# Row maxima in 64x64 TensorE tiles, 64 queries of two heads to a row block, in an attention and expert block

## The diff under test

A block of maxima is now 64 queries of two heads (on the 128 partitions) for each of two row groups, where it was 128 queries of one head. The blocks of the diagonal are filled to 64 keys exactly: in each chunk four diagonal steps fill 512 columns of two banks and one fills 256. The 512 keys of the chunk before take one step per 64 queries. Every matmul of maxima and scores covers 64 rows by 64 columns of the array, so a step has four (maxima) or two (scores) for each it had before, or two. PM holds one spot per partial maximum with no ring, the maxima of a job lie in one 128x128 block, which is turned by one transpose, and the four placing DMAs move 128-byte pieces. The mask is one matmul per quarter instead of two. The orders of all engines and the banks are new.

```diff
-FILLS = [[
-    ([(0, 0, 1), (1, 1, 1), (2, 2, 1), (3, 3, 1)], True, (0, 16, 8)),
-    ([(2, 0, 2), (3, 0, 2)], False, (17, 8, 1)),
-    ([(1, 0, 1), (3, 2, 1)], False, (9, PILE * HEAD_SPOTS, 18)),
...
+def shared(short, long):
+    return [(short, 0, short + 1), (long, 0, long + 1)], HALF, (region(long) * SPOTS - short - 1, 8)
+DIAGONALS = [
+    ([(3, 0, 4)], 4 * HALF, (region(3) * SPOTS, 1)),
+    shared(2, 4),
+    shared(1, 5),
+    shared(0, 6),
+    ([(7, 0, 8)], CHUNK, (region(7) * SPOTS, 1)),
+]
+BEFORE = [([(row, -8, 8)], CHUNK, ((region(row) * SPOTS + (3 if row < CQ or row == 7 else 7)), 1)) for row in range(ROWS_OF_CHUNK)]
+FILLS = [DIAGONALS, BEFORE + DIAGONALS]
...
 # VectorE, maxima
-                    v_.tensor_reduce(spots, two_banks(step).rearrange("p h (a s n) -> p h a s n", a=2, n=P), AX.X, ALU.max
+                    v_.tensor_reduce(maxima, two_banks(step)[:, :, 0:spots * wide_].rearrange("p h (s n) -> p h s n", n=wide_), AX.X, ALU.max
...
 # TensorE, maxima
-                        for half in range(2):
-                            for h in range(PILE):
...
-                                t_.matmul(keys, SHOW_TO[half][rows], HIDE[rows].unsqueeze(1).broadcast_to([ROWS, CQ, ROWS]),
+                        for h, a, rows, half in quarters:
+                            bank_ = bank(step, h)[half].rearrange("p (s k) -> p s k", k=HALF)
+                            hidden_ = bank_[:, ends_at[0] - 1:ends_at[-1]:max(ends_at[-1] - ends_at[0], 1)]
+                            t_.matmul(hidden_, SHOW[rows], HIDE[rows].unsqueeze(1).broadcast_to([ROWS, len(parts), ROWS]),
+                                      start=True, stop=False, skip_group_check=True)
...
+                        for h, a, rows, half in quarters:
+                            mm = t_.matmul(bank(step, h)[half, (end - count) * HALF:end * HALF],
+                                           QS[rows, grp * PAIRS_OF_HEADS + a, tokens:tokens + HALF],
+                                           KS[rows, grp, keys:keys + count * HALF],
...
 # TensorE, scores
-                        mm = t_.matmul(bank(step)[:, at:at + width], KS[rows, grp, (b * QT + kb) * P:(b * QT + kb + 1) * P],
-                                       QS[rows, grp * PAIRS_OF_HEADS + j // PILE, last - width:last], start=True, stop=True)
+                        for half in range(2):
+                            keys = (b * QT + kb) * P + half * HALF
+                            mm = t_.matmul(bank(step)[half * HALF:(half + 1) * HALF, at:at + width], KS[rows, grp, keys:keys + HALF],
+                                           QS[rows, grp * PAIRS_OF_HEADS + j // PILE, last - width:last], start=True, stop=True)
...
 # SyncE, maxima turned and placed
-                    sp.dma_start_transpose(MT[:, n % 2], MPW[:, n % 2].rearrange("p i n -> p (i n)")).then_inc(m_turned[n % 2], 16)
+                    sp.dma_start_transpose(MT[:, n % 2:n % 2 + 1], MPW[:, n % 2]).then_inc(m_turned[n % 2], 16)
...
-                            sp.dma_start(QS[row:row + 1, pairs, tokens],
+                            sp.dma_start(QS[row:row + 2, grp * PAIRS_OF_HEADS + a, tokens],
+                                         MT[lines, n % 2, a * HALF:(a + 1) * HALF]).then_inc(m_rows[n % 2], 16)
...
```

More of the change, by code:

```diff
@@ L55, with region @@
 JOBS = [(b, c, g) for b in range(BATCH) for c in range(CHUNKS) for g in range(KVH)]
+HALF = P // 2
+ROWS_OF_CHUNK = 2 * CQ
 SPOTS = 8
-HEAD_SPOTS = QT * SPOTS
-FILLS = [[
-    ([(0, 0, 1), (1, 1, 1), (2, 2, 1), (3, 3, 1)], True, (0, 16, 8)),
-    ([(2, 0, 2), (3, 0, 2)], False, (17, 8, 1)),
-    ([(1, 0, 1), (3, 2, 1)], False, (9, PILE * HEAD_SPOTS, 18)),
[L67 to L90, removed]
+LINES = ROWS_OF_CHUNK * PILE * 2
+LOW, HIGH = CQ, ROWS_OF_CHUNK - CQ
+def region(row):
+    return 2 * row + 1 if row < CQ else 2 * (ROWS_OF_CHUNK - 1 - row)
+def shared(short, long):
[9 more added lines that the diff above has]
+FILLS = [DIAGONALS, BEFORE + DIAGONALS]
+MAXIMA = [(o, f, *fill) for o, (_, c, _) in enumerate(JOBS) for f, fill in enumerate(FILLS[c])]
+M_DONE = [max(at for at, m in enumerate(MAXIMA) if m[0] == o) + 1 for o in range(len(JOBS))]
+OUT_TILES = list(range(TILES))
+JOBS_BEFORE = [max(o for o, (b, c, _) in enumerate(JOBS) if (b, c) == (t // QT, t % QT // CQ)) + 1 for t in OUT_TILES]
 DIAGONAL = 3
@@ L114 @@
     PE=(
[L115 to L119, removed]
@@ L120 @@
-        "mvssmeaEmssvmsseearyssmssvssssmvEEssmssvsmssvssmssvmsemssssvmsmeEvsmssvmssEeassvvssssssEyeassssvvsss"
-        "sEysssssseyassssvvssssarvvsssssseEyssssvvvvrErEayaaayayyyy"),
-    ACT=(
[L123 to L127, removed]
+        "pxPxxxjjjjxxxjmjmmjxmmjxmxJmmxJmmmxJxmmJxmsmJxmsmmsssJmssmJmsssmxssmssmssmsssvmssssvmsssmsvmmJmmsssv"
@@ new lines @@
+        "msssmvvssmmssrssmvsmssssmssmsvmsssmvmsssrrssmmssvmssvsmssvssmvmssmsvssmvmsmssvmsssvmsmssmssmsssmsvmm"
+        "sssvsssmvmsmsssmrssmssmvmssmssvmsmssvmsmssvsssssssvvsssssssvmvssmvsmssrsssmmsrsmsssvmmsssvmsssvsmmss"
+        "vssmmssvssmvmsmssmsvssmsvmsssmvsmssvmsssmvssmssmrssssmvssmvmmssssrvsssssvmssvvmssmeasssrresssasmssss"
+        "EEssmemsvmssssvmsmsvvmssEessmvvmssmssmsrreEyssmssaymmssEyaemsssvssmvmmssyaEssmyssmmvvemssssvmmssvsss"
+        "mvmssemssEaareevmsssyssssmvmssssEEssvmssssvmssvmsmssvemssmvmssvssmsseEvvssmEaeEssvssssssryEeassssvvs"
@@ new lines @@
+        "sssyssssssyaessssssvvvssvssssssEyaeEassssvvvvErryayaaayyyy"),
+    ACT=(
+        "xNxNxNlxlzNjjxzzlNlxjNjjNxNzlxjjzzxzxlzJjxzJzxlJlxJzszxJxsssslssJJssxsssssssssslssssssssvlJssssssvss"
+        "sssssssssslsssssvsssssslsssssssvssssssssssssssssssssslssssssvsssssslsssssssssssssssssssvssssssssssGs"
+        "ssssssssssssssslsssvssssssssssssssssssssssvssssssssssssssvsssssssvssesssaessasssssssssesssssvsssessv"
+        "ssssessssassaessssssssassssesssssssssvssseasaeessssssssssssssssssssssssvsssseesssseassssssssasssesss"
+        "ssssssssassssvesssssssssasessassvaaaa"),
@@ L128 @@
     DVE=(
-        "nWzzpnnPzjnzjjjjjjmmmmmjMmmmmmmmmmMmmmmMmmmMmmmmmmmmmmmmmMmmmrmbmmmmmrrbmbmmmMmmmmmmmmmmmmmmmMmmmmmm"
-        "rmbmmmmMgmmmrrbmbmMmmmmmMmmmmmmmMmmmmmMmmmmmmrmrbbmGmmerMbmEemrEmbemmmmEemmmrebEymmrebmyymMmEmmmEyme"
-        "mmymmmmmEmemMeerbymmEmEmmmmemmEmmMeEeEyeEyeyrbErerbEbyEyyyyyy"),
+        "nWnzzpzznPjjnjjmjjmmjmmmMjmmmmmmmMmmmmmMmmmmmmmmMmmmmmmmmMmrmbmmmmmmmrrbbmmmmmMmmmmmmmmmmmmMmmmmrmmm"
+        "bmmmmmmMgmmmrbmmrbmMmmmMmmmmmmMmmmmmMmmmmmrmbmmmrGbmmmeMrrbbemEEmmmemmmEmemmmrrbbEyemymmMEymemmmyEmy"
@@ L132 @@
+        "mmmemmmmmErMebeemymmEEmmmmmmmmEeemMEeErybEeyyeyEEeErbrbyyyyyy"),
     POOL=(
-        "nnnjnjlljjlljRjllMjljqlMsMlssqMqslssssMqlssqslqsslsMsqlssMssMsslqslMMsssMcMscsssscsMsEssEssEsEssMEss"
-        "EsEMEEssEsMEEsssEEEE"),
+        "nnnjjllnjjlljjRljMljllMqqlMsqssslMqsslsMsqsslsssssMqlqssMsllsMssqsMMsslMssMscccssssMsEssEssEssEMEssE"
+        "sMsEsssEEMEEEssEsEEE"),
     SP=(
-        "kkkkktkuktkutkutuktukkktutuktukttukccucttuutwuwwwwtuwytyuwwwtyyuwyywyyywwwwyyywyyyy"),
+        "kkkkktkukktutukktuktuktuktuktuttkukcccutututuwwwwwtuyywyytuwwwtuyyywywywwwwwyyyyyyy"),
@@ L144 @@
 BANKS = (
[L145 to L151, removed]
+    "01-23140231014556201624506702560427670460136451036512035162350162503215071340753401-523402-532057324"
+    "03725--7015347031405370127051-20175-0237542306524035-2537-012750421-045-10356-0256-24056245064526-04"
+    "623-2360235601530156153-615301-50317-05634-3540167--013456720-345-70345673046730645-63501-5071-03517"
+    "-0135270123-5713457-3417-35671-3467-13674-6127046172307234-0264501-234560247--4162017456720345160325"
+    "41063715035612-5132-150723045--402613402136701426701356075124507642-052340123501235--013456-1305-065"
+    "1-305610753043750246324670-246017423-60142-630-13640-12046-20460742307--712405172-073425103405712--3"
+    "5701273450172310457-1-03-2450673240524367----0213010234010")
 FILLED = dict(range=1, turned=1, project=1, projected=1, maxima=2, scores=1, product=1, untwisted=1, experts=1, factors=1, flat=1, output=1)
@@ L204, in build @@
         IDF = sb("IDF", [P, P])
-        MASKS = sb("MASKS", [P, ROWS + 2 * P], BF16)
-        HIDE = MASKS[:, 0:ROWS]
-        SHOW_TO = [MASKS[:, ROWS + a * P:ROWS + (a + 1) * P] for a in range(2)]
+        MASKS = sb("MASKS", [P, 2 * ROWS], BF16)
+        HIDE, SHOW = MASKS[:, 0:ROWS], MASKS[:, ROWS:2 * ROWS]
         ONE = sb("ONE", [1, P])
@@ L213, in build @@
         QS, KS = STACKS[:, 0:QH // PILE, :], STACKS[:, QH // PILE:SLABS // PILE, :]
[L214 to L217, removed]
+        MX = sb("MX", [P, 2, PILE, ROWS_OF_CHUNK])
+        MPW = sb("MPW", [P, 2, P], F16)
+        MP = MPW[:, :, 0:LINES].rearrange("p s (h c j) -> p s h c j", h=PILE, c=2)
+        MT = sb("MT", [P, 2, P], F16)
         WMAX = sb("WMAX", [P, 1])
@@ L224, in build @@
         VA = sb("VA", [P, UNITS, QT, VW])
-        PM = sb("PM", [P, 2, GRP, QT, SPOTS])
-        PM2 = sb("PM2", [P, GRP, CQ, SPOTS // 4])
+        PM = sb("PM", [P, KVH, CHUNKS, PILE, ROWS_OF_CHUNK, SPOTS])
```

(95 more changed lines are left out.)

## What the kernel has to compute

```python
attn = jnp.einsum('bhqd,bhkd->bhqk', q, k) / np.sqrt(HD)      # per head, 1024 x 1024
attn = jnp.where(mask[None, None], -jnp.inf, attn)            # causal
attn = jax.nn.softmax(attn, axis=-1)                          # needs the maximum of each row
out = jnp.einsum('bhqk,bhkd->bhqd', attn, v)
x = x + attention(layernorm(x)) @ wo + experts(layernorm(x))
```

## The kernel as it stood

| what | value |
|---|---|
| median of 3 runs | 272.37 us (272.29 to 272.38) |
| profiled execution, span | 269.7 us |
| TensorE (PE) busy | 248.7 us, 92% |
| VectorE (DVE) busy | 224.5 us, 83% |
| ScalarE (ACT) busy | 216.3 us, 80% |
| GpSimd (POOL) busy | 125.9 us, 47% |
| chain that ended last | PE 63%, DVE 17%, ACT 9%, issue 6% |

### One profiled run, no edit

One profiled execution on the slowest core, in us unless ns is written; L12 is line 12 of the kernel. 1 busy time (PEld: TensorE's weight loads), 2 busy tenths in 40 slices (PEclk: granted clock), 3 DMA queues, 4 the chain that ended last, 5 costly groups with the idle time before them and its releaser, 6 DMA issues.

```text
span 269.7 us, 6324 instructions
## 1 busy us (share of the span) xinstructions
PE 248.7 (92%) x2312; PEld 115.3 (43%) x2325; DVE 224.5 (83%) x312; ACT 216.3 (80%) x518; POOL 125.9 (47%) x260
## 2 busy tenths in 40 slices
PE   5675899999999999998999998999999999999996
PEld 5342556533444242334443344346433522444384
DVE  3843899999999999999999999999999889722152
ACT  1699889897998798998887889884758798899821
POOL 8575557497899441073330854624204333424130
PEclk9999999999999999999999999999999999999999
DMA  7627062432124101202125501101110320232114
GB/s 233 202 62 160 17 136 62 100 77 64 22 60 102 38 4 23 60 19 63 22 50 152 154 6 22 40 19 22 22 21 2 79 52 11 58 108 71 23 41 134
DMA packets 49102, 17.62 MB, mean 65 GB/s; under 512 B 43120, under 2 KB 48560, under 8 KB 49072
## 3 DMA queue, kind: packets, MB, share of 16 engines
q1 hardware_dynamic: 48384, 16.43, 25.2%
q10 hardware_dynamic: 688, 0.79, 0.9%
HBM read 4.46 MB, written 2.10 MB: 24 GB/s over the span
## 4 chain that ended last, share of the span: by engine, by line
PE 63%; DVE 17%; ACT 9%; issue 6%; POOL 3%; POOLq 0%; ACTq 0%; DVEq 0%
PE ps L826 19%; PE ps L807 11%; DVE PM L671 10%; PE ps L792 9%; PE ps L766 6%; ACT PR L557 5%; PE ps L866 5%; PE ps L845 5%; PE ps L864 3%; PE ps L784 2%; PE ps L835 2%; PE ps L853 1%; PE ps L756 1%; DVE STAT L633 1%; DVE AO L695 1%
## 5 line engine op out<-in xcount | busy, mean ns | idle before, releaser
L557 ACT ACTIVATE PR<-ps 128x512 f32<-128x512 f32 (+1 forms) x320 | 155.6, 578 | 25.6 <-PE ps L807 24.2
L671 DVE TENSOR_REDUCE PM<-ps 128x8 f32<-128x1024 f32 x144 | 168.6, 1217 | 4.2 <-PE ps L792 3.5
L826 PE MATMUL ps<-PR,VA 128*32 128x512 f32 (+3 forms) x768 | 76.2, 494 | 0.6 <-ACT PR L557 0.4
L807 PE MATMUL ps<-STACKS 64*128 64x512 f16 (+3 forms) x384 | 68.3, 327 | 1.1 <-ACT PR L557 0.4
L465 POOL TENSOR_SCALAR_AFFINE_SELECT PR<-PR 128x512 f32<-128x512 f32 x64 | 39.7, 637 | 58.4 <-ACT PR L557 58.4
L792 PE MATMUL ps<-STACKS 64*128 64x128 f16 (+2 forms) x640 | 58.0, 261 | 1.8 <-DVE PM L671 1.5
L792 PEld LDWEIGHTS ps<-STACKS 64*128 64x128 f16 x640 | 25.8, 94 | 34.8 <-DVE PM L671 20.1
L807 PEld LDWEIGHTS ps<-STACKS 64*128 64x128 f16 x384 | 22.3, 93 | 38.8 <-ACT PR L557 20.8
L480 POOL TENSOR_TENSOR HB<-MIXED,GATE 128x512 bf16<-128x512 f32 x16 | 16.7, 1042 | 34.4 <-DVE MIXED L725 27.1
L826 PEld LDWEIGHTS ps<-PR,VA 128*32 128x32 f32 x768 | 17.9, 108 | 28.3 <-issue 23.8
L766 PE MATMUL ps<-WP,XT 128*128 128x392 f32 x64 | 24.7, 512 | 4.6 <-ACT XT L503 4.1
(11 more groups left out here) (94 smaller groups left out, 249.7 us busy)
## 6 DMA issues: line engine op xcount, KB each, us to landing
X<-x SPq DMA_DIRECT2D x8, 256.0 KB, 6.4
out<-X SPq DMA_DIRECT2D x16, 128.0 KB, 1.8
MIXED<-w SPq DMA_DIRECT2D x3, 512.0 KB, 3.8
STACKS<-MT SPq DMA_DIRECT2D x64, 2.0 KB
WP<-w_proj ACTq DMA_DIRECT2D x1, 392.0 KB, 4.4
WO<-wo ACTq DMA_DIRECT2D x1, 256.0 KB, 6.2
STACKS<-MIXED SPq DMA_TRANSPOSE x16, 3.3
MT<-MPW SPq DMA_TRANSPOSE x16, 2.4
```

Source lines behind the costliest of these rows:

```text
L557: a.activation(PR[:, k % RING, j, 0:width], bank(step)[:, 0:width], ACT.Exp, scale=scale_bits).then_inc(s_exp, 1)
L671: v_.tensor_reduce(spots, two_banks(step).rearrange("p h (a s n) -> p h a s n", a=2, n=P), AX.X, ALU.max).then_inc(m_max, 1)
L807: mm = t_.matmul(bank(step)[:, at:at + width], KS[rows, grp, (b * QT + kb) * P:(b * QT + kb + 1) * P], QS[rows, grp * PAIRS_OF_HEADS + j / ...
L826: mm = t_.matmul(o_bank(o)[VW * j:VW * (j + 1), CHUNK - width:CHUNK], VA[:, b * KVH + grp, kb, :], PR[:, n % RING, j, at:at + width], star ...
```

## Timing with the edit

Change in run time: -1.4%.

The changed kernel takes 268.72 us (median of 5 runs, 267.47 to 269.1) where the kernel before takes 272.37: a ratio of 0.9856, interval 0.9828 to 0.9884, or 3.65 us less. The profile shown is of the execution of 267.47 us; its span is 265.7 us, where that of the kernel before is 269.7. One later execution, of the changed kernel with some of TensorE's work put back, ran at a mean granted clock of 0.572 and took 392.01 us; the median given for that run leaves it out.

The account below looks back on a forecast made before the run. VectorE was taken to bound the maxima stretch, TensorE close behind; VectorE gives about 8 us, the tail none, and TensorE lets some three quarters through, about 6 us, so 266 us (259 to 276).

Parts of the forecast that it names:

- VectorE's saving: On VectorE where maxima are made: 16 reductions of 512 instead of 1,024 columns save 8.6 to 9.7 us; about 8 us counted.
- "rows" reductions: On VectorE: these reductions were to grow by perhaps 0.5 us.
- nearly full, lets through: In the maxima stretch: TensorE, busy 28.83 of 30 us, lets some three quarters of VectorE's saving reach the end, about 6 us.
- TensorE's relief: On TensorE: two mask matmuls of 256 columns become one of 64 or 128, giving back about half of 13.2 us.
- The loads: On TensorE: some 700 more matmuls and weight loads add 10 to 20 us of load work, most hidden behind streaming.
- strongest way to end slower: TensorE binds because extra loads and matmuls are not hidden, adding about 10 us net, to 282 us; slower had chance 0.27.
- The placing of the maxima: Turning and placing of maxima was held to be off the bound; no size given.
- Quarters run together: On TensorE: four quadrant matmuls at once cost nothing extra if they run together.
- The narrow reduction: On VectorE: reducing 512 columns instead of 1,024 takes 0.54 to 0.61 us off each of 16 reductions.
- The tail: After 230 us, with the maxima done and TensorE and ScalarE bounding what is left: gives no gain.

## Looking back

### Why the direction was right and the gain too large

**The main cause.** Sixteen of VectorE's 144 reductions fell from 1.22 to 0.69 us, 8.4 us of the engine that was busiest where maxima are made. With these reductions alone made long again in the changed kernel, it took 273.46 us instead of 268.72: the whole gain of 3.65 us and 1.1 us more were gone. On the chain that ended last, the reductions then held 26% of the span; in the changed kernel they hold 9%, and 2% with 16 more of them shortened, while TensorE's share goes from 51 to 58 and 72%. So the gain hangs on the shorter reductions, and TensorE takes over as they shrink.

**Why less than half came through: the step that missed.** VectorE's saving was sized well: 8.4 us, less 0.5 us by which the "rows" reductions grew, against about 8 forecast. What missed is the share of it that TensorE, "nearly full, lets through": three quarters, about 6 us and so 266 us, were forecast, and 3.65 us came. From 50 us to the start of the last reduction VectorE had 8.0 us less to do (175.0 to 167.0; 2.4 of these were done earlier instead), but 4.4 of these turned into idle time (5.0 to 9.4), as its waits for TensorE's maxima rose from 3.2 to 6.3 us. In the kernel before, with the reductions shortened and nothing else changed, these waits rose to 7.2 us and the time fell only to 271.61 us, 0.66 less. With 16 more reductions shortened in the changed kernel they rose to 11.9 us, and the time, 270.02 us, was no better.

**TensorE's relief was mis-sized.** The forecast gave back about half of the 13.2 us that the masks were busy, 6.6 us. That busy time also holds draining. From start to start the masks took 7.2 us of the stream before and 4.8 after, 2.4 us less; by busy time they even rose, 13.2 to 19.5 us. The 16 narrow steps, which the forecast did not count for TensorE, give about 1.8 us more (0.11 each). TensorE's total busy time fell only from 248.7 to 246.9 us. With about 2.8 us of TensorE's work put back into the changed kernel it took 269.93 us, 1.2 us more, part of which may be a later start. With 3.5 us taken from the old kernel's TensorE, beside the shorter reductions, that kernel took 270.09 us, 1.5 us below the shorter reductions alone. So both engines bind, in turns: in the changed kernel VectorE is busy 29.64 of the 30 us from 80 to 110 us, and TensorE 29.37 of those from 110 to 140. Work taken from one of them comes through only in part.

**The loads were mis-sized, on the safe side.** The forecast feared 10 to 20 us more weight-load work from some 700 more loads. There are 3,029 instead of 2,325, but four of the small ones ran together in 0.11 us, and TensorE's load time fell from 115.3 to 112.8 us. Of the strongest way to end slower, 282 us because TensorE binds on unhidden loads, the loads did not come; that TensorE binds came in part.

**The placing of the maxima was put at nothing.** The forecast held turning and placing to be off the bound. In the changed kernel TensorE's score matmuls waited twice for placed maxima, 0.70 and 1.01 us; before, none did. On the chain that ended last, DMA transfers, these among them, take 6% of the span and their issue 3%, where the kernel before has none. What this cost at the end was not measured.

**What held.** Quarters run together: four score matmuls of 512 columns took 0.41 us where two in tiles twice as wide took 0.39. The narrow reduction takes 0.69 us, so 0.53 us was saved on each, just under the 0.54 to 0.61 forecast, and the "rows" reductions grew by the 0.5 us that were forecast (3.9 to 4.4). The tail gave almost nothing, as forecast: 39.7 us from the last reduction's start to the end of the span before, 39.3 after.

**What stays open.** Of the 3.65 us, lighter work on both engines accounts for 2.1 in the old order. The remaining 1.5 us come only with the new arrangement. The traces point to its earlier start: by 50 us VectorE had done 37.6 us of its work instead of 35.3, both at full clock, while its idle time after that, 9.4 us, is no better than the 8.9 of the old order with both savings. No run tried the start alone. With the old load on VectorE, the new arrangement took 273.46 us and gained nothing.

### What to carry to other kernels

When two engines are both over 95% busy in a stretch, take no fixed share of what one of them saves: look at how little idle time the other has there, and read afterwards whether the wait between them grew by what was saved, in that stretch and not in the whole run, which here added 4.0 us of one wait at the start. Read TensorE's cost of a small group of matmuls from the start of one to the start of the next, over all such groups, not from the modelled busy time. When two kinds of matmul steps alternate and one gets a new tile shape, try the same shape for both: with the maxima alone in 64x64 tiles this kernel took 276.93 us, with the scores in 64x64 as well 268.72, and the kernel before, with both in 64x128, 272.37.

### What the runs showed of the hardware

A change of tile shape between neighbouring matmul groups cost 0.10 us of TensorE (0.32 us from start to start instead of 0.22), and 8.2 us in all where the scores alone went back to 64x128 tiles. The Trainium skill, page "TensorEngine Tiling (Array Packing)", section "Tiling Modes", says that "Changing tiling mode (not just tile) drains the TensorE"; the two timelines agree, with 0.10 us more for one change.

TensorE's granted clock differed between executions of the same kernel. Five of the changed kernel had a mean of 1.0 (267.47 us, the profiled one), 0.994 (268.67), 0.987 (268.96 and 269.1) and 0.986 (268.72). Busy time of TensorE by window (length, PE, PEclk, DMA, GB/s), in the changed kernel:

```profile
5.00:8.00 3.00, 1.55 (x8) 1.00 1.08 364
8.00:12.00 4.00, 3.94 (x18) 1.00 0.70 220
...
24.00:28.00 4.00, 2.98 (x42) 1.00 0.61 104
```

and in the run with 16 more reductions shortened:

```profile
5.00:8.00 3.00, 0.90 (x7) 1.00 1.08 348
8.00:12.00 4.00, 3.77 (x13) 0.57 0.74 236
...
24.00:28.00 4.00, 3.40 (x16) 0.50 0.87 199
```

In the second the engine had been busy for 0.90 us of the 3 before the stretch in which the clock fell (1.55 in the first, where it stayed), and from 24 to 28 us it ran at 0.50, the lower level of 1.2 GHz, all through. Its first reduction came 2.4 us later. With differences of a microsecond in this kernel, the clock of the first 30 us has to be looked at before a cause is named.
